# The first sequence's q-head transfers, issued by two engines

## The edit

ScalarE gets two new steps in the head's list, `rope1/0` and `rope4/0`, in which it issues the four transfers of the first and of the fourth q tile of the first sequence; SyncE skips them there. Its list has them behind its copy of v (`V/0`) and ahead of its first exponentials. All tables of places are replaced by a new set. Within them, the first two row maxima (`top0`, `top1`) now stand behind `cut3` in DVE's list, and in each later sequence `V` stands ahead of `rope2` in TensorE's list.

```diff
 LAGS = {
-    PE: {..., "turn": (3.29, 2.54, 2.99, 2.72)},
-    ACTS: {..., "leave": (12.28, 4.51, 8.54, 3.28)},
-    DVE: {"top": (-0.11, -1.06, 0.44, -0.55), "rden": (0.86, 0.82, 1.6, 0.84)},
-    POOL: {"norm": (0.55, 1.01, 1.34, 0.85)},
+    PE: {..., "turn": (3.4, 2.54, 3.1, 2.72)},
+    ACTS: {..., "leave": (12.62, 4.44, 8.95, 3.28)},
+    DVE: {"top": (0.03, -0.92, 0.48, -0.51), "rden": (0.84, 0.86, 1.6, 0.9)},
+    POOL: {"norm": (0.52, 0.98, 1.34, 0.85)},
 EACH_SEQUENCE = {
-    PE: {"xnT": 2.33, "rope0": 3.1, "rope1": 3.17, "rope2": 5.03, "V": 5.33, "rope3": 6.57, ...},
-    ACTS: {"lna": 1.19, "xnT": 1.62, "V": 5.63, "fc0": 6.47, "fc1": 8.88, "y": 10.65},
+    PE: {"xnT": 2.25, "rope0": 3.1, "rope1": 3.19, "V": 4.99, "rope2": 5.47, "rope3": 6.5, ...},
+    ACTS: {"lna": 1.23, "xnT": 1.54, "V": 5.29, "fc0": 6.4, "fc1": 8.66, "y": 10.65},
...
 HEAD = {
-    PE: {..., "V/0": -3.04, "rope4/0": -2.98, "warm7": -2.34, "warm6": -1.96, "fc0/0": 0.97, "fc1/0": 1.59, "y/0": 4.01,
-          "dft0": 7.11, "dft1": 9.87, "dft2": 10.21},
-    ACTS: {"lna/0": -13.34, "xnT/0": -7.75, "V/0": -4.64, "fc0/0": 0.94, ...},
-    DVE: {..., "rope4/0": -0.13, "cut3": -0.04},
+    PE: {..., "V/0": -4.06, "rope4/0": -4, "warm7": -2.47, "warm6": -1.72, "fc0/0": 0.89, "fc1/0": 1.68, "y/0": 4.16,
+          "dft0": 7.44, "dft1": 9.87, "dft2": 12.16},
+    ACTS: {"lna/0": -11.18, "xnT/0": -8.79, "V/0": -4.58, "rope1/0": -3.77, "rope4/0": -1.17, "fc0/0": 0.9, ...},
+    DVE: {..., "rope4/0": -0.3, "cut3": -0.03},
...
             def weave(it, chunk, b, n):
+                if it.kind == "start" and f"rope{n}/{b}" in HEAD[ACTS]:
+                    return
...
                         act_fn(o_T[:, 4 * G:4 * G + 4, at:at + P], heads(o_bank, 4), ACT.Copy).then_inc(oT_ready, 1)
+                    elif name.startswith("rope"):
+                        n = int(name[4:])
+                        act.wait_ge(rope_done, it.count(chunk, NB * NR * 2, (n + 1) * 2))
+                        for j in range(2):
+                            for odd in range(2):
+                                nc.scalar.dma_start(q_rot[odd:P:2, 2 * (n - 1) + j, b * S:(b + 1) * S],
+                                                    direct[n][j * D:(j + 1) * D, odd, :]).then_inc(rope_in[n], 16)
```

More of the change, by code:

```diff
@@ L69 @@
 LAGS = {
-    PE: {"weigh": (-3.31, 5.005, 5.005, 3.37), "score": (0.01, 0.01, 0.01, 0.01), "turn": (3.29, 2.54, 2.99, 2.72)},
-    ACTS: {"exps": (-0.11, -0.8, 0.1, -0.82), "copy": (2.47, 1.68, 2.27, 2.41), "leave": (12.28, 4.51, 8.54, 3.28)},
-    DVE: {"top": (-0.11, -1.06, 0.44, -0.55), "rden": (0.86, 0.82, 1.6, 0.84)},
-    POOL: {"norm": (0.55, 1.01, 1.34, 0.85)},
+    PE: {"weigh": (-3.31, 5.005, 5.005, 3.37), "score": (0.01, 0.01, 0.01, 0.01), "turn": (3.4, 2.54, 3.1, 2.72)},
+    ACTS: {"exps": (-0.11, -0.8, 0.1, -0.82), "copy": (2.47, 1.68, 2.27, 2.41), "leave": (12.62, 4.44, 8.95, 3.28)},
+    DVE: {"top": (0.03, -0.92, 0.48, -0.51), "rden": (0.84, 0.86, 1.6, 0.9)},
+    POOL: {"norm": (0.52, 0.98, 1.34, 0.85)},
     SP: {},
@@ L76 @@
 EACH_SEQUENCE = {
-    PE: {"xnT": 2.33, "rope0": 3.1, "rope1": 3.17, "rope2": 5.03, "V": 5.33, "rope3": 6.57, "fc0": 7.64,
-          "rope4": 7.8, "fc1": 9.6, "y": 11.2},
-    ACTS: {"lna": 1.19, "xnT": 1.62, "V": 5.63, "fc0": 6.47, "fc1": 8.88, "y": 10.65},
-    DVE: {"ln": 0.14, "xnT": 2.18, "rope0": 3.64, "rope1": 4.08, "rope2": 5.93, "rope3": 6.8, "rope4": 8.38},
-    POOL: {"ln": 0.2, "rope0": 3.6, "rope1": 5.72, "rope2": 5.92, "fc0": 7.38, "rope3": 8.22, "rope4": 8.27,
+    PE: {"xnT": 2.25, "rope0": 3.1, "rope1": 3.19, "V": 4.99, "rope2": 5.47, "rope3": 6.5, "fc0": 7.63,
+          "rope4": 7.79, "fc1": 9.6, "y": 11.2},
@@ L82 @@
+    ACTS: {"lna": 1.23, "xnT": 1.54, "V": 5.29, "fc0": 6.4, "fc1": 8.66, "y": 10.65},
+    DVE: {"ln": 0.14, "xnT": 2.15, "rope0": 3.57, "rope1": 4.1, "rope2": 6.29, "rope3": 6.73, "rope4": 8.37},
+    POOL: {"ln": 0.2, "rope0": 3.6, "rope1": 5.74, "rope2": 6.36, "fc0": 7.37, "rope3": 8.15, "rope4": 8.31,
           "fc1": 9.4},
-    SP: {"ln": 0.07, "rope0": 1.77, "rope1": 4.54, "rope2": 5.33, "rope3": 7.71, "rope4": 8.26},
+    SP: {"ln": 0.07, "rope0": 1.77, "rope1": 4.56, "rope2": 5.33, "rope3": 7.71, "rope4": 8.26},
@@ L84 @@
 }
 EACH_CHUNK = {
[L86 to L95, removed]
+    PE: {"att0/0": 24.85, "att1/0": 24.98, "att0/1": 30.47, "att1/1": 31.35, "x1t": 32.26, "zhT": 37.07,
+          "zT": 40.15, "k": 42.88, "v": 45.75, "r": 45.81, "my": 46.08, "x2": 51.69, "x2t": 52.87, "gT": 57.48,
+          "kk0": 59.26, "kk1": 60.43, "kk2": 61.27, "gr": 61.95, "kk3": 62.7, "kv0": 64.75, "kv1": 64.8},
@@ new lines @@
+    ACTS: {"x1t": 31.65, "x1n": 35.42, "zhT": 36.7, "zT": 40.05, "wkv2": 45.67, "v": 45.82, "r": 46.7, "x2": 51.52,
+          "x2t": 51.93, "x2n": 52.9, "gT": 58.02, "kk0": 59.37, "kk1": 59.72, "kk2": 61.46, "gr": 61.47,
+          "kk3": 62.24},
+    DVE: {"lif0": 12.45, "lif1": 16.8, "xadd": 17.71, "x1/0": 25.14, "x1/1": 32.04, "x1s": 33.15, "mix": 38.82,
+          "wkv0": 44.32, "wkv1": 45.38, "my": 47.25, "wkv3": 47.52, "wkv4": 48.16, "wkv6": 48.38, "wkv5": 50.2,
+          "wkv7": 50.31, "x2s": 52.88, "gmix": 59.4, "kv1": 64.8, "fin": 69.99},
@@ L96 @@
+    POOL: {"x1s": 34.16, "diff": 36.95, "wkv2": 47.29, "wkv4": 48.2, "x2s": 52.39, "fx": 53.61, "gT": 57.61,
           "kk0": 58.95, "kk1": 60.87, "kk2": 61.2, "kk3": 62.51},
-    SP: {"cm": 0, "fin": 71.59},
+    SP: {"cm": 0, "fin": 71.42},
 }
 HEAD = {
-    PE: {"xnT/0": -9.72, "rope0/0": -9.1, "rope1/0": -5, "rope2/0": -4.04, "rope3/0": -3.05, "V/0": -3.04,
-          "rope4/0": -2.98, "warm7": -2.34, "warm6": -1.96, "fc0/0": 0.97, "fc1/0": 1.59, "y/0": 4.01,
-          "dft0": 7.11, "dft1": 9.87, "dft2": 10.21},
@@ L103 @@
[L103 to L108, removed]
@@ L109 @@
-    SP: {"load0": -12.81, "load1": 2.79, "load3": 4.74, "load4": 11.54, "load2": 17.12},
+    PE: {"xnT/0": -10.61, "rope0/0": -10.13, "rope1/0": -5.12, "rope2/0": -4.78, "rope3/0": -4.16, "V/0": -4.06,
+          "rope4/0": -4, "warm7": -2.47, "warm6": -1.72, "fc0/0": 0.89, "fc1/0": 1.68, "y/0": 4.16, "dft0": 7.44,
+          "dft1": 9.87, "dft2": 12.16},
+    ACTS: {"lna/0": -11.18, "xnT/0": -8.79, "V/0": -4.58, "rope1/0": -3.77, "rope4/0": -1.17, "fc0/0": 0.9,
+          "fc1/0": 1.48, "y/0": 3.09, "dft0": 6.91, "dft1": 8.68, "dft2": 13.08},
@@ L110 @@
+    DVE: {"ln/0": -17.63, "cut0": -13.4, "xnT/0": -12.53, "cut1": -8.88, "rope0/0": -5.02, "rope1/0": -4.39,
+          "rope2/0": -4.34, "rope3/0": -4.08, "cut2": -3.93, "rope4/0": -0.3, "cut3": -0.03},
+    POOL: {"ln/0": -17.63, "rope0/0": -13.59, "rope1/0": -11.74, "rope2/0": -7.46, "rope3/0": -4.09,
+          "rope4/0": 0.11, "fc0/0": 2.12, "fc1/0": 3.16},
+    SP: {"load0": -13.08, "load1": 3.26, "load3": 4.74, "load4": 11.81, "load2": 16.57},
 }
 TAIL = {
-    PE: {"x1t@0": 4.27, "x2": 4.48, "x2t": 5.54, "gT": 9.01, "x1t@1": 9.42, "warm0": 9.75, "zhT@0": 15.16,
[7 rows of a table removed]
@@ L120 @@
-    ACTS: {"x1t@0": 3.59, "x2": 4.66, "x2t": 4.86, "x1n@0": 5.53, "x2n": 6, "gT": 8.45, "zhT@0": 8.52,
[6 rows of a table removed]
-    DVE: {"wkv6": 0.71, "wkv5": 0.93, "wkv7": 2.52, "x1s@0": 4.07, "x2s": 4.43, "gmix": 9.08, "x1s@1": 11.5,
[5 rows of a table removed]
-    POOL: {"fx": 1.98, "x1s@0": 5.71, "x2s": 7.02, "gT": 8.36, "x1s@1": 12.62, "diff@0": 14.49, "kk0": 16.05,
[4 rows of a table removed]
-    SP: {"fin": 19.3, "fin@0": 46.26, "fin@1": 48.62},
+    PE: {"x1t@0": 3.93, "x2": 4.35, "x2t": 5.34, "gT": 8.58, "x1t@1": 9.39, "warm0": 9.62, "zhT@0": 15.77,
[7 rows of a table added]
+    ACTS: {"x1t@0": 3.78, "x2": 4.53, "x2t": 4.84, "x1n@0": 5.4, "x2n": 6.36, "gT": 8, "zhT@0": 8.39,
[6 rows of a table added]
@@ L139 @@
+    DVE: {"wkv6": 1.73, "wkv5": 1.99, "wkv7": 2.39, "x1s@0": 3.94, "x2s": 4.3, "gmix": 8.95, "x1s@1": 11.47,
[5 rows of a table added]
+    POOL: {"fx": 5.11, "x1s@0": 5.58, "x2s": 6.89, "gT": 9.09, "x1s@1": 14.27, "diff@0": 15.03, "kk0": 16.58,
[4 rows of a table added]
+    SP: {"fin": 21.71, "fin@0": 46.26, "fin@1": 48.58},
 }
```

## What the kernel has to compute

```python
xn = _layernorm(x)                       # (16, 256, 128)
q = _apply_rope(heads(xn @ Wq), cos, sin)    # 16 heads of 64
k = _apply_rope(heads(xn @ Wk), cos, sin)    # 4 heads
scores = einsum('bkgqd,bkpd->bkgqp', qg, k) * D ** -0.5   # causal, then softmax
x = x + (softmax(scores) @ v) @ Wo + spiking_ffn(xn)      # the ffn has W_fc and W_proj
...                                      # a second layer: RWKV mixing, gated ffn, an FFT product
```

## Where the time went without the edit

| what | before |
|---|---|
| median of three runs | 709.45 us (709.33 to 710.06) |
| the profiled execution's own time | 711.51 us |
| its span in the trace | 709.7 us |
| TensorE matmul busy | 657.7 us (93%) |
| DVE busy | 495.6 us (70%) |
| ScalarE busy | 504.7 us (71%) |
| GpSimd busy | 480.2 us (68%) |
| mean granted TensorE clock | 0.981 |

### One profiled run, no edit

How to read it: one execution, slowest core, us unless ns; L and a number is a source line. 1 busy time by engine, 2 the same in 40 slices (tenths; PEclk the granted TensorE clock), 3 DMA queues, 4 the chain that set the end, 5 groups by cost and what they waited for, 6 DMA issues and landing times. The chain is left out here.

```text
span 709.7 us, 15072 instructions
## 1 busy us (share of the span) xinstructions
PE 657.7 (93%) x4328; PEld 459.8 (65%) x4328; DVE 495.6 (70%) x1211; ACT 504.7 (71%) x1619; POOL 480.2 (68%) x476
## 2 busy tenths in 40 slices
PE   4598999899999999999999999999999999997856
PEld 4476777667756777567756777567756777555444
DVE  6365655688658885778659885778658885675762
ACT  1378776877797777877797777877797777874422
POOL 3375847576887678686887678686787678645443
PEclk9799999999999999999999999999999999999979
DMA  4232312030211202020211202020211202000000
GB/s 129 79 90 72 98 42 65 9 79 19 53 31 41 72 17 64 8 79 24 52 30 40 70 18 63 9 80 22 53 29 41 70 21 56 2 16 0 1 15 15
DMA packets 35463, 31.50 MB, mean 44 GB/s; under 512 B 6112, under 2 KB 32480, under 8 KB 35424
## 3 DMA queue, kind: packets, MB, share of 16 engines
q1 hardware_dynamic: 35424, 31.03, 16.3%
HBM read 7.94 MB, written 2.10 MB: 14 GB/s over the span
## 5 line engine op out<-in xcount | busy, mean ns | idle before, releaser
L1171 POOL TENSOR_TENSOR probs<-probs,rden 128x512 f32<-128x512 f32 x192 | 205.8, 1078 | 104.6 <-DVE rden L1010 104.6
L793 ACT ACTIVATE probs<-s_bank,negmax 128x256 f32<-128x256 f32 (+1 forms) x512 | 208.5, 437 | 55.8 <-DVE negmax L953 55.8
L953 DVE TENSOR_REDUCE negmax<-s_bank 128x2 f32<-128x512 f32 (+1 forms) x192 | 123.5, 685 | 102.7 <-PE s_bank L617 102.6
L809 ACT ACTIVATE probsT<-t_bank 128x512 f32<-128x512 f32 x192 | 115.5, 627 | 18.6 <-PE t_bank L629 18.6
L612 PE MATMUL s_bank<-k_rot,q_rot 64*128 64x256 f32 (+1 forms) x1024 | 111.1, 347 | 14.0 <-ACT probs L793 7.9
L612 PEld LDWEIGHTS s_bank<-k_rot,q_rot 64*128 64x128 f32 x1024 | 76.9, 190 | 64.3 <-issue 50.3
L793 ACT ACTIVATION_READ_ACCUMULATOR probs<-s_bank,negmax 128x1 f32 x512 | 114.1, 223 | 0.0
L629 PE MATMUL t_bank<-ident,probs 128*128 128x128 f32 x768 | 111.7, 274 | 2.0 <-POOL probs L1171 2.0
L1178 POOL TENSOR_TENSOR direct<-direct,crossed 128x512 f32<-128x512 f32 x80 | 101.2, 1274 | 10.8 <-DVE crossed L1028 9.2
L629 PEld LDWEIGHTS t_bank<-ident,probs 128*128 128x128 f32 x768 | 88.9, 140 | 24.7 <-issue 19.2
L647 PE MATMUL o_bank<-probsT,v_sb 128*64 128x256 f32 (+1 forms) x640 | 104.6, 440 | 0.3
(11 more groups left out here) (157 smaller groups left out, 1235.0 us busy)
## 6 DMA issues: line engine op xcount, KB each, us to landing
q_rot<-direct SPq DMA_DIRECT2D x256, 64.0 KB, 2.0
k_rot<-direct SPq DMA_DIRECT2D x64, 64.0 KB, 2.0
x_tok<-in_x_rows SPq DMA_DIRECT2D x16, 128.0 KB, 2.6
x_cm<-in_x_cols SPq DMA_DIRECT2D x8, 256.0 KB, 3.1
out_cols<-fin SPq DMA_DIRECT2D x7, 256.0 KB, 2.1
o_T<-in_wq SPq DMA_DIRECT2D x1, 512.0 KB, 4.5
wo<-in_wo SPq DMA_DIRECT2D x1, 512.0 KB, 3.8
rot<-in_rot SPq DMA_DIRECT2D x1, 384.0 KB, 5.0
```

The costliest lines, as they stand in the source:

```text
L793: ins = act_fn(p[:, i, :], s[:, i, :], ACT.Exp, bias=negmax[:, u % S_BUFS, i:i + 1], accum_out=den[:, u % P_BUFS, i:i + 1])
L809: act_fn(probsT[:, u % PT_BUFS, :], t_bank[u % T_BUFS][:], ACT.Copy).then_inc(pt_done, 1)
L953: nc.vector.tensor_reduce(negmax[:, u % S_BUFS, 0:n], heads(s_bank[u % S_BUFS], n), AX_X, ALU.max, negate=True).then_inc(negmax_done, 1)
L1171: tt(p, p, rden[:, u % P_BUFS, 0:n].unsqueeze(2).broadcast_to([P, n, 512 // n]), ALU.mult).then_inc(normed_p, 1)
```

## A guess before measuring

The prediction took TensorE to bound the body, with the change acting in the head. Gains of 2.2 and 1.6 us made 3.8, less 0.8 for side effects: 709.45 - 3.0 = 706.4 us, range 703.8 to 709.6.

## Timing with the edit

Faster: a run takes 0.77% less time than it did.

| what | before | after |
|---|---|---|
| median | 709.53 us (709.33 to 710.87, 6 runs) | 704.26 us (702.98 to 705.86, 6 runs) |
| ratio | | 0.9923, 95% interval 0.9909 to 0.9938 |
| the profiled execution's own time | 711.51 us | 704.04 us |
| its span | 709.7 us | 702.2 us |

The kernel is 5.3 us faster. The two spans differ by 7.5 us, but the profiled execution of before was 2 us above its own median; so the spans overstate the gain, and what follows compares when the same step is reached in both traces.

What follows compares the result with a forecast made beforehand.

Steps and rivals of the forecast that it cites:

- The body carries a head start whole: Body: TensorE is busy 84.83 of 86 us, so time won in the head should reach the end almost whole.
- The first scores start at 20.4 us: Head: ScalarE issues the first q tile and SyncE the second, so the first scores start 2.2 us earlier than 22.58 us.
- The second scores are then held by the exponentials, 3.8 us in all: Head: the earlier weight cut leaves the second scores waiting only for ScalarE's exponentials; another 1.6 us, 3.8 us in all.
- The fourth tile's pieces on ScalarE cost nothing: Head: ScalarE issues the fourth q tile's pieces before about 22.9 us, ahead of the exponentials, at no cost.
- 0.8 us taken off for the body's new order and for bunching: Body and tail: 0.8 us deducted for the changed order and for work bunching behind the earlier start.
- The other side, a body order that costs 0.3 us in each sequence: Body: 0.3 us lost in each of 16 sequences, 4.8 us, outweighs 3.8, giving 710.5 us; chance of slower 0.13.

## Review

### Why the prediction was right, and where it missed

The change made the kernel 5.3 us faster (709.53 to 704.26 us, ratio 0.9923), and the main cause is the head. TensorE's steps from the second sequence on start 4.4 us earlier. ScalarE's share of the issuing brings the first scores forward by 2.3 us, the feed-forward weight is cut (split into its upper part and the rest) before it is needed, and SyncE, with eight of its 16 pieces gone, loads the second sequence's input 4.9 us earlier. With only the divided transfers and the earlier cut put into the kernel before, it took 705.90 us against 710.41 us on its chip, ratio 0.9930, which can't be told from the whole change.

The forecast was a gain of 3.0 us, for 706.4 us. The direction and the head as its place were right. The size was too small by 2.3 us: the 0.8 us that was taken off for side effects did not come, and gains came in its place. The wait for the second sequence's input was not in the prediction at all. That the 3.8 us added up for the head was luck in this respect: they were kept because the fourth tile's pieces left SyncE's list too, and the prediction saw no use in that.

**The body carries a head start whole: right.** A full body (TensorE busy 84.83 of 86 us between 147 and 233 us, before and after) kept it. The unit of attention at 117 us came 4.87 us earlier than before, and the one at 615 us 5.06 us earlier.

**The first scores start at 20.4 us: right.** They start at 20.25 us, 2.33 us earlier where 2.2 were forecast. SyncE needs 5.02 us to issue eight pieces and ScalarE 2.46 us for four, 0.62 to 0.63 us a piece on either. The two issue at the same time and the pieces land about as fast:

```profile
q_rot<-direct SPq DMA_DIRECT2D x248, 64.0 KB, 2.0
...
q_rot<-direct ACTq DMA_DIRECT2D x8, 64.0 KB, 2.1
```

The Trainium skill, on the page "DMA: Bandwidth & Descriptors", section "Rules for kernel authors", says that spreading transfers over several issuing engines doesn't raise bandwidth and saves only the sequencer's issuing time. The trace agrees in that the landing time stayed at 2.0 to 2.1 us and the win was issuing time; here that was what the first scores waited for.

**The second scores are then held by the exponentials, 3.8 us in all: right for the second scores, incomplete for the time.** They start 3.82 us earlier and wait 0.82 us for the exponentials. The prediction added two gains, 2.2 us of the transfers and 1.6 us of the cut, as if each could be kept without the other, and followed the chain no further than the second scores. The next thing that TensorE needs is the second sequence's input for its transposes, which SyncE loads behind all its q pieces. Before the change this was already the last thing that the transposes waited for (0.34 us). With the earlier cut alone the second scores came 1.4 us earlier, and TensorE then waited 2.32 us for that input: transposes at 33.13 us (32.96 before), ratio 1.0009, nothing won. With the divided transfers alone the input was early, but the wait of 2.02 us for the cut weight stayed: transposes 2.7 us earlier, ratio 0.9949. With both they came 4.4 us earlier, ratio 0.9930. Each change removes a wait that would have eaten some or all of the other's gain. This is read from the traces, one of each kernel; of the times, 0.9949 and 0.9930 can't be told apart, and only 1.0009 stands clear of both.

The wait for the input costs more than its length. When the load was put one place further ahead, with the earlier cut and undivided transfers, the transposes came 1.27 us earlier than in the kernel before, but the third unit of attention came 0.30 us later, with a granted clock of 0.54 from 33 to 36 us where it was 1.00 before, and the time was unchanged (ratio 0.9993).

**The fourth tile's pieces on ScalarE cost nothing: right, but they also bring something that the prediction didn't see.** ScalarE had issued them by 22.82 us, and its first exponentials, which waited for DVE, began at 23.63 us. With only the first tile on ScalarE, and the earlier cut, the first scores start as early (20.17 us), but the input is loaded at 24.38 instead of 21.86 us, the transposes come 2.0 us later, and the ratio is 0.9988 (0.9975 to 1.0000) where it is 0.9930 (0.9905 to 0.9955) with both tiles. The fourth tile isn't needed early. Taking it off SyncE is what clears the way for the load behind it.

**0.8 us taken off for the body's new order and for bunching: the term that was mis-sized.** Instead of a loss the traces show gains. From the second scores to the third unit another 0.6 us was won: the clock is back at 2.4 GHz for the second scores (16 products in 1.16 us, 1.59 before), which is 0.4 of it. From the third to the 93rd unit of 96 it was 0.7 us (4.40 to 5.06), while the kernel with only the divided transfers and the earlier cut went from 4.41 to 4.09 us. Of this, 0.45 us comes before the seventh unit, where the new places have moved a product of the FFT matrix out of the way. That this product is the cause was not isolated, and the times can't show it.

The tail adds to this in the traces. Behind the last attention unit TensorE needs 70.2 and 70.3 us to its last product in the two kernels with the new places, and 71.5 to 72.8 us in six kernels with the old ones, the kernel before being the slowest of them. So at least 1.2 us came from the tail's new places there, and up to 1.3 us of the 2.5 us between before and after can be the slow execution that was profiled of before.

With zero for this term the sum of 3.8 would have given 705.7 us. With the 0.6 and 0.7 us added it is 5.1 us, near the 5.3 measured, but that leaves the tail out, and with at least 1.2 us of the tail it is over 6. The traces don't add up to the measured time more closely than this, and how the last 1.5 us of it divide between attention and tail stays open.

**The other side, a body order that costs 0.3 us in each sequence: it did not happen.** Nor do the new places show a gain by themselves: with all of them and undivided transfers the kernel took 711.01 us against 710.41, ratio 1.0003 (0.9984 to 1.0021). That interval leaves room for about 1 us from the tail.

### What to carry to other kernels

When a queue's pieces are handed to another engine, look at what stands behind them in the queue as well as at what waits for them: here the load behind the last tile decided whether the second gain counted. Follow a gain past the next wait to the next input that comes from outside the sped-up chain, and test two parts of a change apart and together before adding their gains. Where an engine is nearly full for the rest of the kernel, as here with 84.83 of 86 us, microseconds won ahead of it are kept almost one for one.

### What the runs showed of the hardware

A short gap can cost more than its length. With only the feed-forward weight cut earlier, TensorE idled 2.32 us and, with 0.44 us of transposes between, 0.99 us more; the granted clock was 0.67 in the stretch from 33 to 36 us where it was 1.00 before. The transposes came 0.17 us later than before, and the third unit of attention 1.46 us later. Two more kernels with the earlier cut show the same. With the first q tile alone on ScalarE (idle 3.18 and 0.99 us) the transposes were 2.43 us early and the third unit 1.07 us early. With the load one place further ahead (idle 1.17 and 0.99 us) the transposes were 1.27 us early and the third unit 0.30 us late, with a clock of 0.54 in the same stretch.

The same gap need not have the same effect. Between the 17th and the 21st unit the kernel before and the one with only the earlier cut have the same wait of 2.0 us for the exponentials. This is what stands behind it in the kernel before, and then in the one with only the earlier cut:

```profile
132.45 1.16 PE L612 MATMUL s_bank<-k_rot,q_rot 64*128 64x128 f32 x16 [2.01 <-ACT probs L793]
133.55 0.80 PE L617 MATMUL s_bank<-maskb,identb 128*128 128x512 bf16 x2
134.28 0.69 PE L557 MATMUL w_bank<-ident,x_tok 128*128 128x128 f32 x2
134.90 1.97 PE L647 MATMUL o_bank<-probsT,v_sb 128*64 128x256 f32 x8
```

```profile
133.88 1.16 PE L612 MATMUL s_bank<-k_rot,q_rot 64*128 64x128 f32 x16 [2.00 <-ACT probs L793]
134.97 0.61 PE L617 MATMUL s_bank<-maskb,identb 128*128 128x512 bf16 x2
135.71 0.44 PE L557 MATMUL w_bank<-ident,x_tok 128*128 128x128 f32 x2
136.19 1.08 PE L647 MATMUL o_bank<-probsT,v_sb 128*64 128x256 f32 x8
```

Eight products took 1.97 us in the one and 1.08 in the other, and the second catches up 1.2 us. The granted clock from 134 to 138 us was 0.59 in the one and 1.00 in the other. The clock falls at this step in four traces: of the kernel before, of the changed one, of the one with divided transfers and earlier cut, and of the one with the new places and undivided transfers. It doesn't in the four others. There is one trace of each, so whether that belongs to the kernel or to the execution stays open. For this reason the head's gains are compared at the third unit, and not only at the end.
